# Attention and linear attention, one core: score tiles in more row buffers, half-block stores, two reordered job lists

## The diff under test

Linear attention, the last block's order; `on` becomes an entry of its own, so that the VectorE multiply of chunk 3 is placed by it:

```diff
-  ("y", b, 0), ("r", b, 2), ("o", b, 3), ("oT", b, 1), ("y", b, 1), ("r", b, 3), ("oT", b, 2), ("y", b, 2), ("oT", b, 3), ("y", b, 3)]
+  ("y", b, 0), ("r", b, 2), ("o", b, 3), ("oT", b, 1), ("r", b, 3), ("oT", b, 2), ("y", b, 1), ("on", b, 3), ("y", b, 2), ("oT", b, 3), ("y", b, 3)]
...
-  plan += [("B", ("g", 0, 1))] + part("A", ("oT", last, 1), ("r", last, 3)) + [("B", ("u", 0, 1)), ("B", ("g", 0, 2)), ("A", ("oT", last, 2))]
-  plan += [("B", ("u", 0, 2)), ("A", ("y", last, 2)), ("B", ("g", 0, 3)), ("B", ("u", 0, 3)), ("A", ("oT", last, 3)), ("B", ("g", 0, 4)), ("A", ("y", last, 3))]
+  plan += [("B", ("g", 0, 1))] + part("A", ("r", last, 3), ("on", last, 3)) + [("B", ("u", 0, 1)), ("B", ("g", 0, 2))]
+  plan += part("A", ("on", last, 3), ("oT", last, 3)) + [("B", ("u", 0, 2)), ("B", ("g", 0, 3)), ("A", ("y", last, 3)), ("B", ("u", 0, 3)), ("B", ("g", 0, 4))]
```

Attention: two more homes (the halves of `xs[2]`, whose rows are now loaded later), stores of normed rows by halves, and changed rules for homes, norms, outputs and copies:

```diff
-  homes = ... [("x2", n) for n in range(6, 10)] ...
+  homes = ... [("x2", n) for n in range(4, 10)] ...
...
-  if w == "x2" and (i >= n // 2 or made < 2 * CH):
+  if w == "x2" and (made < 2 * CH or (i, k) >= (n // 2, CH) or i != n // 2 and n < 8):
...
-  stored = ("norms", n // 2, CH // 2)
+  stored = ("norms", n // 2, CH // 2 * (n % 2))
...
-  ... k >= tiles(i) - (6 if 2 < i < NB - 2 else 4) and ("gT", i + 1) not in order:
+  ... k >= tiles(i) - (6 if i == 4 else 4) and ("gT", i + 1) not in order:
...
-  if norms and k >= (1 if i == 2 else 2) and ("gT", i + 1) not in order:
+  if norms and k >= 2 and ("gT", i + 1) not in order:
       order.append(norms.pop(0))
-      if i < CH and norms:
-          order.append(norms.pop(0))
-  if outputs and (u not in (0, 2) or i == 1):
+  if outputs and (i == 1 or u not in ((0, 1, 2, 3) if i == NB - 1 else (0, 2))):
...
-  on_dve = {x[1:] for n, x in enumerate(raws) if n % 4 == 3}
+  at_turn = {x[1:] for i in range(1, NB) for x in order[order.index(("gT", i)):order.index(("mb", i)) + 4] if x[0] == "r"}
+  on_dve = {x[1:] for n, x in enumerate(raws) if n % 4 == 3} - at_turn
...
-  pool_order.append(("bo", x[0]))
+  if x[0] < CH or ("nb", x[0] - 1) in pool_order:
+      pool_order.append(("bo", x[0]))
+  else:
+      biased.append(x[0])          # issued behind ("nb", i) of the block before
...
-  w, n_r = (4, 5)[n_r % 2] if n_r < 4 else n_r % (2 if i < 2 else 3), n_r + 1
+  w, n_r = (4, 5)[n_r % 2] if n_r < 4 else 5 if n_r == 4 else n_r % (2 if n_r < 8 else 3), n_r + 1
...
-  sp.dma_start(x3_dram[b], xs[b]).then_inc(spilled[b], 16)
+  for half in range(2):
+      of_half = slice(2 * half, 2 * half + 2)
+      wait_for(sp, 0, (A, ("norm", b, 2 * half + 1)))
+      sp.dma_start(x3_dram[b][:, of_half, :], xs[b][:, of_half, :]).then_inc(spilled[2 * b + half], 16)
```

More of the change, by code:

```diff
@@ L268, in stage_a @@
             c = name[2] if len(name) > 2 else None
-            if kind not in ("w", "x", "xl"):
+            if kind not in ("w", "x", "xl", "on"):
                 pe_order.append(name)
@@ L309, in stage_a @@
             ahead = next(((x[1], x[2]) for x in order[n + 2:n + 3] if x[0] == "oT" and x[1:] != (last, 3)), None)
-            if name == ("y", last, 2):
-                ahead = (last, 3)
+            if kind == "on":
+                ahead = name[1:]
             if ahead:
@@ L798, in stage_b @@
                 n_front += 1
-                banks[name] = (w, w + 1) if name[0] != "x2" or name[1] < NB - 2 else (2 * name[2], 2 * name[2] + 1)
+                banks[name] = (w, w + 1) if name[0] != "x2" or name[1] < NB - 2 else (2 * name[2], 2 * name[2] + 1) if name[1] < NB - 1 else (2 - 2 * name[2], 3 - 2 * name[2])
             else:
@@ L1078, in stage_c @@
     x_in = [s.sem(f"c_x_in{b}") for b in range(here)]
-    spilled = [s.sem(f"c_spilled{b}") for b in range(SPILL)]
+    spilled = [s.sem(f"c_spilled{n}") for n in range(2 * SPILL)]
     back_in = [s.sem(f"c_back_in{b}") for b in range(SPILL)]
@@ L1092, in alone @@
         return k < 2 or k >= CH * i
-    homes = [("rows", n) for n in range(OWN)] + [(w, b) for b in (0, 2, 4) for w in ("Qh", "Ql")] + [("x2", n) for n in range(6, 10)] + [("x3", n) for n in range(2 * SPILL)]
+    homes = [("rows", n) for n in range(OWN)] + [(w, b) for b in (0, 2, 4) for w in ("Qh", "Ql")] + [("x2", n) for n in range(4, 10)] + [("x3", n) for n in range(2 * SPILL)]
     def home_of(home):
@@ L1129, in open_home @@
         _, i, k = raws[made]
-        for home in sorted(unused, key=lambda h: (h[0] not in ("Qh", "Ql"), h[0] != "x2", last_use.get(h, (0, 0))[0])):
+        for home in sorted(unused, key=lambda h: (h[0] != "x2" or h[1] // 2 != i, h[0] not in ("Qh", "Ql"), h[0] != "x2", last_use.get(h, (0, 0))[0])):
             w, n = home
-            if w in ("Qh", "Ql") and (made < whole(n + 1) or i == NB - 2 and k >= 2 * NB or i == NB - 1 and k >= 2 * NB):
+            if w in ("Qh", "Ql") and (made < whole(n + 1) or i == NB - 2 and k >= 2 * NB + 2 or i == NB - 1 and k >= 2 * NB):
                 continue
-            if w == "x2" and (i >= n // 2 or made < 2 * CH):
+            if w == "x2" and (made < 2 * CH or (i, k) >= (n // 2, CH) or i != n // 2 and n < 8):
                 continue
             if w == "x3" and home not in last_use:
-                stored = ("norms", n // 2, CH // 2)
+                stored = ("norms", n // 2, CH // 2 * (n % 2))
                 if stored not in order or sum(x[0] == "pv" for x in order[order.index(stored):]) < 3:
@@ L1194, in stage_c @@
                 pass
-            if i + 1 < NB and k >= tiles(i) - (6 if 2 < i < NB - 2 else 4) and ("gT", i + 1) not in order:
+            if i + 1 < NB and k >= tiles(i) - (6 if i == 4 else 4) and ("gT", i + 1) not in order:
                 while made < whole(i + 1):
@@ L1224, in stage_c @@
     dve_order, act_order, pool_order, counts = [], [], [], []
-    to_sub, to_exp = [], []
+    to_sub, to_exp, biased = [], [], []
     subs_on_dve = {(NB - 1, k) for k in range(2, CH * (NB - 1), 6)} | {(i, k) for i in range(1, NB) for k in (0, 1)}
@@ L1248, in stage_c @@
             (dve_order if name[1:] in on_dve else act_order).append(("cp", *name[1:]))
+            if name[1:] == (1, 1):
+                dve_order.insert(len(dve_order) - 1 if name[1:] in on_dve else len(dve_order), ("mb", 0))
             if name[1:] == (1, CH):
@@ L1256, in stage_c @@
         elif kind == "mb":
-            dve_order.append(("mb", i))
+            if i:
+                dve_order.append(("mb", i))
             to_sub += [(i, k) for k, _ in units(i)]
@@ L1280, in stage_c @@
                 dve_order += [("var", i), ("neg", i)]
-                pool_order += [("rstd", i), ("nb", i)]
+                pool_order += [("rstd", i), ("nb", i)] + [("bo", biased.pop(0)) for b in biased[:1]]
         counts.append((name, (len(pe_order), len(act_order), len(dve_order), len(pool_order))))
@@ L1339, in load_ahead @@
         wait_for(sp, 0, (prev["M"], ("VT", NB - 1)))
-        for b in (1, 2):
-            sp.dma_start(xs[b], x2_dram[b]).then_inc(x_in[b], 16)
+        sp.dma_start(xs[1], x2_dram[1]).then_inc(x_in[1], 16)
     def spill(sp):
         for b in range(SPILL):
[L1346 to L1349, removed]
-            sp.dma_start(x3_dram[b], xs[b]).then_inc(spilled[b], 16)
+            if b + 2 < here:
+                wait_for(sp, 0, *[(M, last_use["x2", n][1]) for n in (2 * b + 4, 2 * b + 5)])
+                sp.dma_start(xs[b + 2], x2_dram[b + 2]).then_inc(x_in[b + 2], 16)
+            for half in range(2):
+                of_half = slice(2 * half, 2 * half + 2)
+                wait_for(sp, 0, (A, ("norm", b, 2 * half + 1)))
+                sp.dma_start(x3_dram[b][:, of_half, :], xs[b][:, of_half, :]).then_inc(spilled[2 * b + half], 16)
         for b in range(SPILL):
-            sp.wait_ge(spilled[b], 16)
             for half in range(2):
+                sp.wait_ge(spilled[2 * b + half], 16)
                 if ("x3", 2 * b + half) in last_use:
@@ L1364, in copy_needs @@
         if home[0] == "x3":
-            eng.wait_ge(spilled[home[1] // 2], 16)
+            eng.wait_ge(spilled[home[1]], 16)
         elif home[0] == "x2":
-            wait_for(eng, 0, (prev["M"], ("VT", NB - 2)))
+            wait_for(eng, 0, (prev["M"], ("VT", NB - 1 if home[1] < 6 else NB - 2)))
         needs = [(M, ("r", i, k)), (V, ("max", i, k))]
@@ L1994, in program @@
         plan = part("A", None, ("y", last - 1, 3)) + part("B", None, ("x", 0, 1)) + part("A", ("y", last - 1, 3), ("o", last, 2))
-        plan += [("B", ("g", 0, 0))] + part("A", ("o", last, 2), ("r", last, 2)) + [("B", ("u", 0, 0))] + part("A", ("r", last, 2), ("oT", last, 1))
-        plan += [("B", ("g", 0, 1))] + part("A", ("oT", last, 1), ("r", last, 3)) + [("B", ("u", 0, 1)), ("B", ("g", 0, 2)), ("A", ("oT", last, 2))]
-        plan += [("B", ("u", 0, 2)), ("A", ("y", last, 2)), ("B", ("g", 0, 3)), ("B", ("u", 0, 3)), ("A", ("oT", last, 3)), ("B", ("g", 0, 4)), ("A", ("y", last, 3))]
```

(10 more changed lines are left out.)

## The program it belongs to

```python
x = layernorm(x + L0_attn(x))   # linear attention: 16 heads, chunks of 64, rms norm, times wo
x = layernorm(x + L0_ffn(x))    # fp8: gelu(x @ wg0) * (x @ wg1) @ w_linear
x = layernorm(x + L1_attn(x))   # one head of 128:
                                #   q, k, v = x@Wq+bq, x@Wk+bk, x@Wv+bv
                                #   causal softmax(q k^T / sqrt(128)) v, then @ Wo + bo
x = layernorm(x + L1_ffn(x))    # base + shared + top-2 routed low-rank experts
```

## Baseline

| | before |
|---|---|
| median of three runs | 1505.39 us (1503.48 to 1506.55) |
| profiled execution | 1504.49 us, span 1502.4 us |
| busy: PE, DVE, ACT, POOL | 1433.5, 972.2, 775.7, 314.9 us |
| PE share of the span | 95% |
| mean granted clock of PE | 0.989 |
| the four activations of one step of the feed-forward in B (L867, L870, L873, L876) | 1.02, 1.06, 1.01, 1.05 us |

### One profiled run, no edit

One profiled execution on the slowest core, in us unless ns is written; L12 is line 12 of the kernel. 1 busy time (PEld: TensorE's weight loads), 2 busy tenths in 40 slices (PEclk: granted clock), 3 DMA queues, 4 the chain that ended last, 5 costly groups with the idle time before them and its releaser, 6 DMA issues. The chain is left out here.

```text
span 1502.4 us, 24878 instructions
## 1 busy us (share of the span) xinstructions
PE 1433.5 (95%) x10064; PEld 1045.0 (70%) x10064; DVE 972.2 (65%) x1862; ACT 775.7 (52%) x1098; POOL 314.9 (21%) x199
## 2 busy tenths in 40 slices
PE   8999999999999999898999999998888999899998
PEld 6677777777777776444555555556767788788886
DVE  3355545454645467797778778784667676667665
ACT  4433333333423335678867877864446565643333
POOL 0021212111212124000000000003246576640001
PEclk9999999999999999999999999999999999999999
DMA  7203030313121251001101101000301100021112
GB/s 273 82 28 111 27 111 28 111 31 107 56 83 27 89 187 39 22 0 57 56 2 56 57 17 40 1 17 26 97 29 57 57 29 1 1 79 62 56 57 84
DMA packets 48131, 88.38 MB, mean 59 GB/s; under 512 B 7201, under 2 KB 15009, under 8 KB 46610
## 3 DMA queue, kind: packets, MB, share of 16 engines
q1 hardware_dynamic: 48018, 86.80, 16.9%
HBM read 57.43 MB, written 29.36 MB: 58 GB/s over the span
## 5 line engine op out<-in xcount | busy, mean ns | idle before, releaser
L1004 PE MATMUL psum<-early,high 128*128 128x512 fp8e4 x1024 | 233.4, 379 | 5.9 <-DVE low_r L976 4.1
L1004 PEld LDWEIGHTS psum<-early,high 128*128 128x128 fp8e4 x1024 | 97.7, 98 | 124.1 <-DVE low_r L976 5.5
L411 POOL TENSOR_TENSOR rms<-ms,mhalf 128x16 f32<-128x16 f32 x30 | 88.4, 2946 | 342.4 <-DVE ms L474 342.4
L126 PE MATMUL psum<-Qh_r,Kh 128*128 128x512 f32 (+1 forms) x272 | 112.0, 412 | 17.6 <-ACT high L1410 6.5
L1011 PE MATMUL psum<-high,b_act 128*128 128x512 fp8e4 x512 | 115.4, 379 | 1.3 <-DVE Ql_r L981 0.8
L126 PE MATMUL psum<-early_r,high_r 128*128 128x512 f32 x256 | 106.6, 417 | 5.8 <-DVE early_r L437 5.8
L1484 DVE TENSOR_TENSOR c_gm<-psum,c_gm 128x512 f32<-128x512 f32 (+2 forms) x136 | 87.1, 640 | 28.9 <-PE psum L128 12.3
L128 PE MATMUL psum<-Qh_r,Kl 128*128 128x512 f32 (+1 forms) x272 | 104.9, 386 | 0.0
L127 PE MATMUL psum<-Ql_r,Kh 128*128 128x512 f32 (+1 forms) x272 | 104.8, 385 | 0.0
L580 ACT ACTIVATE early<-psum 128x512 f32<-128x512 f32 x64 | 38.3, 598 | 122.3 <-PE psum L128 117.2
L128 PE MATMUL psum<-early_r,low_r 128*128 128x512 f32 x256 | 101.4, 396 | 0.0
(11 more groups left out here) (288 smaller groups left out, 3432.7 us busy)
## 6 DMA issues: line engine op xcount, KB each, us to landing
low<-x_dram SPq DMA_DIRECT2D x9, 1024.0 KB, 5.6
wst<-in_L_ffn_w_gating SPq DMA_DIRECT2D x16, 512.0 KB, 4.7
xs<-in_L_attn_x SPq DMA_DIRECT2D x8, 1024.0 KB, 7.4
high<-x_dram SPq DMA_DIRECT2D x8, 1024.0 KB, 8.1
xt<-in_x_turned SPq DMA_DIRECT2D x7, 1024.0 KB, 4.8
x_dram<-xs SPq DMA_DIRECT2D x7, 1024.0 KB, 4.9
x_dram<-low SPq DMA_DIRECT2D x5, 1024.0 KB, 4.3
wst<-in_L_ffn_w_linear SPq DMA_DIRECT2D x16, 256.0 KB, 4.5
```

The lines of the kernel that those rows point to most:

```text
L126: tensor.matmul(out, hi_w, hi_x, start=first, stop=False, skip_group_check=True)
L411: nc.gpsimd.tensor_tensor(rms_of(b, c), ms_of(b, c), const["mhalf"][:, 0:H], ALU.pow).then_inc(*done)
L1004: last = t.matmul(out[:, h, :], w8g[:, tile + k, (2 * m + h) * P:(2 * m + h + 1) * P], x8[:, u, k, :], start=k == 0, stop=k == DC - 1)
```

## Measured

Change in run time: -1.4%.

| | before | after |
|---|---|---|
| median of four executions | 1504.5 us (1503.48 to 1506.55) | 1483.84 us (1483.04 to 1488.34) |
| ratio after / before | | 0.9863 (0.9843 to 0.9883) |
| profiled execution, span | 1504.49, 1502.4 us | 1483.04, 1481.0 us |
| PE busy, idle | 1433.5, 68.9 us | 1421.1, 59.9 us |
| mean granted clock | 0.989 | 0.998 |

What follows compares the result with a forecast made beforehand. The prediction took TensorE to bound the kernel and subtracted 5.5 us for the end of linear attention and 6 us for attention from 1505.4 us, giving 1494 us, range 1485 to 1503.5 us.

Steps and rivals of the forecast that it cites:

- That TensorE bounds the kernel: Whole kernel: TensorE is busy for 1433.5 of 1502.4 us, so only its idle time and low-clock time can be won.
- End of linear attention: Last projections of linear attention: waits and low clock cost 8.5 us at most, of which 5.5 us would be kept.
- new waits for ScalarE: End of linear attention: closer feed-forward steps, each needing 4.1 us of activations on ScalarE, would make TensorE wait there.
- two old waits: End of linear attention: projections of chunks 2 and 3 wait 1.90 and 3.40 us; both waits should go.
- Attention: Attention, 1050 to 1200 us: earlier scores and a freer GpSimd would shorten some waits, gaining 6 us.
- a quarter of the sum: Attention, 1050 to 1200 us: one share of 25.7 us, idle time and clock loss together, taken as 6 us.
- waits for score copies into the buffers of x: Attention: TensorE waits 6.5 us for score copies out of PSUM; the change would help some of its waits.
- Copies moved to ScalarE as a danger: Seven block turns: copies delay ScalarE's other operations, each turn grows 1.5 us; about 1510 us; chance of slower 0.11.

## Afterwards

### Why the prediction was right in direction and too small

**What made the kernel faster.** Between the two profiles the span fell by 21.4 us. 13.7 us of that are eight stretches, called falls below, in which TensorE's granted clock stood at its half level (1.2 of 2.4 GHz), each 3.4 us long and so worth 1.7 us; all eight are gone. The rest, about 8 us, is idle time of TensorE. (TensorE's own rows split it as 12.4 us of busy and 9.0 us of idle time.) The chain is: long waits of TensorE (1.9 to 3.4 us) were split or removed, and the clock no longer fell behind them. The direct proof that the clock counts is a kernel with the old order that ran matmuls with unread results in six of the waits: it did more work and took 1500.6 us in place of 1505.3, and its profile has no fall at the six places.

**That TensorE bounds the kernel: right.** It was idle for 68.9 us before and 59.9 us after, and every gain can be found on it.

**End of linear attention, 5.5 us forecast: right.** It gained 6.3 us, in the profile and with this part alone on the old kernel (1498.95 against 1505.29 us). Two falls of the clock make 3.4 us of it, shorter waits the rest; new waits for ScalarE of 1.1 and 0.4 us appeared, as forecast. Of the two old waits, both forecast to go, one stays at 0.85 us.

**Attention, 6 us forecast: the mis-sized term.** It gave 15.1 us between the profiles. The prediction added TensorE's idle time from 1050 to 1200 us, 19.2 us, and its loss to the low clock there, 6.5 us, and took a quarter of the sum. The step that failed is this one share for both. A quarter of the idle time is 4.8 us, and 4.9 us came. A quarter of the clock loss is 1.6 us, and 10.2 us came: the clock came back whole once the long waits were cut up, six falls of 1.7 us. The sum also looked at 1050 to 1200 us only, and so left out two of these six falls, at 1040 and 1309 us. That the idle part came out so near is partly luck: it was gained over a longer stretch than the one it was estimated from, and the waits for score copies into the buffers of x, which the prediction named first, did not shrink (6.9 us in sum, 6.5 before).

**Copies moved to ScalarE as a danger: wrong.** The prediction's strongest reason for a loss was that score copies moved from VectorE to ScalarE would lengthen every block turn, to about 1510 us. With these copies back on VectorE the kernel took 1489.5 us, slower than any execution of the changed kernel.

**Which part did it.** Four parts, each put back alone (the start of attention with its PSUM banks; the engine of the copies at the block turns; the order of the last turn; the row buffers with their stores and pace), gave medians of 1488.5 to 1490.4 us at lower mean clocks, 0.992 to 0.996, against 1483.0 to 1488.3 us for the eight executions of the whole change, at 0.995 to 0.998 (on different chips, where the kernel before took 1504.2 to 1505.4 us); the row buffers alone, added to the new end of linear attention, gave only 2.8 us. So no one of the four places makes the gain by itself. The later bias addition is not shown to matter: without it 1486.9 us, within the changed kernel's own spread.

**The spread of the result.** The 1483.84 us lie 1.2 us under the forecast range. The changed kernel run again gave 1486.68 us, which lies inside it, and over eight executions the middle is 1485.5 us. Span times mean clock, the span that the work would need at the full level, is 1478 to 1479 us in all eight, so the spread is again the clock: two waits of 2.85 and 2.10 us are left in this kernel, and the profile of the second run shows a fall behind the first of them, the profile of the first run none. The wait of 2.85 us is one that the change made itself, by a third PSUM bank: with the old two banks it became 0.77 and 1.40 us, but the kernel took 1485.6 us, with a fall elsewhere. The spread does not rescue the attention term: 19.9 us over eight executions would still be well over the 11.5 us forecast.

**What stays open.** The shares of the four places overlap, since their kernels also show falls behind waits that were not put back; they can't be told apart to better than about 2 us. Why a wait is followed by a fall in one execution and not in another is not shown either. Length alone does not decide it: with the copies at the turns back on VectorE a fall stood behind waits of 0.80 and 0.96 us, 2 us apart.

The Trainium skill, TensorE: Matmul & The Clock Gate, section "What's actually happening", says that the gate has two settings only, half and full. The traces agree: starts of 512-column matmuls lie 0.23 us apart at full level and 0.43 us behind the falls. Its section "HAM oscillation — how this bites in real kernels" tells of a kernel that pays the gate's cost anew at every wait for an operand; here the cost was paid eight times, 1.7 us each.

### What to carry to other kernels

Where TensorE is busy nearly all the time, multiply span by mean granted clock before estimating: the difference to the span is a term of its own, and here it followed single waits, mostly the longest, and not the sum of waits. Price a reordering by which of these it cuts, and count every fall in the whole stretch that it touches. If a long wait can't be moved, matmuls with unread results in it can pay: 4.7 us here in the old order. On the changed kernel they gave 2.4 us against runs on the same chip, within the spread of all its executions.

### What the runs showed of the hardware

The same wait need not have the same effect: behind 2.85 us of idle time at the same job the next 512-column matmul took 0.50 us in one profile of the changed kernel and 0.80 us in another profile of the same kernel. Waits of 1.9 us were enough for a fall of the clock in the kernel before, while the changed kernel had one of 2.85 us without. So with these waits left in, the time of a kernel moves in steps of about 2 us from execution to execution (the changed kernel: near 1483.6, 1485.5 and 1488.1 us, at clocks of 0.998, 0.997 and 0.995), and differences of that size between two orders show only over several executions.

Low clock need not cost time: one profile with granted clocks of 0.83 at 40 to 60 us and 0.91 at 620 to 640 us, stretches in which TensorE also waits for other engines, has a span of 1482.2 us, as has an execution of the same kernel at a mean clock of 0.998. (The kernel is the changed one with unread matmuls in its two longest waits; the profile's mean clock is 0.995.) So a low clock is to be priced where it stands, and not by the mean alone.
